# Cross-attention and feed-forward: q and k projected undivided with the weights as the stationary operand

### What is the reference?

```python
q = (layernorm(x) @ Wq)   # 32 heads          Wq 512 x 4096
k, v = ctx @ Wk, ctx @ Wv # 8 heads, repeated 4 times each
q, k = rope(q, positions), rope(k, positions)
scores = where(mask == 0, -1e9, q @ k.T / sqrt(128))
x = x + (softmax(scores) @ v) @ Wo            # Wo 4096 x 512
h = layernorm(x) @ U1 @ V1 + b1               # rank 128, 2 x 1376 wide
out = x + (silu(gate(h)) * up(h)) @ U2 @ V2 + b2
```

### What was edited?

- Units q and k are no longer divided. The 128x128 weight tile is the stationary operand and the 128 columns of transposed activations move, in f32, so q and k come out transposed. The host permutes the columns of Wq and Wk and the rows of Wo so that a tile holds the same half of the features (64) of two heads: output partitions are heads-of-a-pair x 64 features.
- The rotation works on transposed data: cosines and sines, gathered by row, are transposed and copied into a table by place. VectorE multiplies twice instead of three times, GpSimd adds with the halves swapped. The transposes of rotated q and k on TensorE and their copies on ScalarE go.
- A score is the sum of two products over 64 rows of partitions; the two heads of a pair lie in the upper and lower 64 partitions and write different PSUM banks.
- Only v and o are divided (20 pieces of two chunks each, before 34), one piece early and one late in each step. v, the probabilities and the context product are plain f32; VectorE instead of GpSimd normalises the probabilities.
- Unit order is q 2, k 1, q 3, v 1 instead of k 1, q 2, v 1, q 3; the ring has 8 weight units instead of 6 and 3 instead of 4 divided ones. The host stores the sliced first four units so that each slice is contiguous. x is fetched after the first slice.
- Output products of head s - 2 are made in step s, four chunks at a time.
- In the feed-forward the mean of the second layer norm is taken out of U1 on GpSimd beforehand, six extra TensorE products into an unused bank stand around the wait for the deviation, and the down products lag 4 chunks instead of 3.

```diff
-SPLIT = {u: 4 if u[0] == "q" else 3 for u in UNITS}
...
+SPLIT_UNITS = [u for u in UNITS if u[0] in "vo"]
+PIECES = [(u, a) for u in SPLIT_UNITS for a in (0, 2)]
+START = 2
+EARLY, LATE, DRAIN = [1] * NG, [1] * NG, 2
+WARM_START, WARM_RANK, WARM_DEV = 14, 4, 2
+RAW, PARTS, OUTS = 8, 3, 3
...
 # TensorE: projection of q and k
+    dst = QB[r % 2][:].rearrange("p (b i h q) -> p i h b q", b=B, i=2, h=2)
+    def tile(c, n, start):
+        return nc.tensor.matmul(dst[:, n // 2, n % 2], raw[:, slot(u), c, n * P:(n + 1) * P], src[:, c, :],
+                                start=start, stop=c == CHUNKS - 1, skip_group_check=True)
...
+    else:
+        pe.wait_ge(*arrived(u, 0))
+        for n in tiles:
+            for c in range(CHUNKS):
+                ins = tile(c, n, c == 0)
...
 # TensorE: scores
-    for p in range(2):
-        for b in range(B):
-            c0 = (p * B + b) * S
-            ins = nc.tensor.matmul(SB[:, c0:c0 + S], qT[:, g % 2, b, 2 * p:2 * p + 2, :]..., kT[:, g, b * S:(b + 1) * S], ...)
+    for b in range(B):
+        for i in range(2):
+            for p in range(2):
+                r = slice(p * S, (p + 1) * S)
+                ins = nc.tensor.matmul(SB[:, p, b * S:(b + 1) * S], qT[r, g % 2, b, i].rearrange("p h q -> p (h q)"),
+                                       kT[r, n, b, i, pair], start=i == 0, stop=i == 1)
...
 # VectorE: rotation
-    tt(a, q, cos, ALU.mult)
-    tt(b[:, :, 0:HALF], q[:, :, HALF:D], msin, ALU.mult)
-    tt(b[:, :, HALF:D], q[:, :, 0:HALF], sin, ALU.mult)
+    tt(t1[:, r % 2]..., q.rearrange("p (b i q) -> p b i q", b=B, q=S), cos[:, n]..., ALU.mult)
+    tt(t2[:, r % 2]..., q.rearrange("p (i h q) -> p i h q", h=2, q=S), sin[:, n]..., ALU.mult)
...
 # TensorE: context
-    for b in range(B):
-        for j, (v, p) in enumerate(((vh, pTh), (vl, pTh), (vh, pTl))):
-            ins = nc.tensor.matmul(OB[:, b, 0:GH * S], v[r, head], p[r, g % 2], start=j == 0, stop=j == 2)
+    for p in range(2):
+        for b in range(B):
+            ins = nc.tensor.matmul(OB[:, b, p * P:(p + 1) * P], v[r, head * D:(head + 1) * D],
+                                   pT[r, g % 2, p * P:(p + 1) * P], start=True, stop=True)
...
 # ScalarE, the loop (high() makes the higher halves and waits for the unit's weights)
+    for s in range(NG):
+        high(EARLY[s])
+        if s >= 1:
+            probs_by_keys(s - 1)
+        exp(s)
+        if s >= 1:
+            heads_high(s - 1)
+        high(LATE[s])
+        if s == 1:
+            values(1)
...
 # TensorE, the loop
     for s in range(NG):
         scores(s)
         if s >= 1:
             transpose_probs(s - 1)
+        if s + 2 < NG:
+            project(("q", s + 2), (0, 1))
+        if s >= NG - 2:
+            output(s - 2, (0, 1))
         if s >= 1:
             attend(s - 1)
+        if s + 2 < NG:
+            project(("q", s + 2), (2, 3))
+        if s == 0:
+            project(("k", 1))
+        if s == 1:
+            values(1)
+        if 2 <= s < NG - 2:
+            output(s - 2, (0, 1))
+        if s >= 2:
+            output(s - 2, (2, 3))
```

More of the change, by code:

```diff
@@ L50 @@
 CHUNKS = 4
-SPLIT = {u: 4 if u[0] == "q" else 3 for u in UNITS}
[L54 to L58, removed]
-NTH_SPLIT = {u: n for n, u in enumerate(SPLIT_UNITS)}
[L60 to L67, removed]
-NTH_PIECE = {piece: n for n, piece in enumerate(PIECES)}
[L69 to L80, removed]
+BY_CHUNKS = 4
+SLICED = {"q": 2, "k": 1, "v": 1, "o": 0}
+SPLIT_UNITS = [u for u in UNITS if u[0] in "vo"]
+NTH_SPLIT = {u: n for n, u in enumerate(SPLIT_UNITS)}
+PIECES = [(u, a) for u in SPLIT_UNITS for a in (0, 2)]
+NTH_PIECE = {piece: n for n, piece in enumerate(PIECES)}
+START = 2
+EARLY, LATE, DRAIN = [1] * NG, [1] * NG, 2
+WARM_START, WARM_RANK, WARM_DEV = 14, 4, 2
+RAW, PARTS, OUTS = 8, 3, 3
+INNER, LAG = 3, 4
+X_AT, MASK_AT = (0, 1), (3, 0)
+ROPES = [u for u in UNITS if u[0] in "qk"]
 NTH_ROPE = {u: n for n, u in enumerate(ROPES)}
@@ L256, in columns @@
[L256 to L276, removed]
+            pool.wait_ge(mask_in, 16)
+            nc.gpsimd.tensor_scalar(mask8[:], mask_raw[:].unsqueeze(1).to_broadcast([P, 2, B * S]), 0.0, 0.0,
+                                    ALU.is_equal, ALU.is_equal).then_inc(mask_ok, 1)
@@ new lines, in rotate @@
+            def rotate(u):
+                r = NTH_ROPE[u]
+                pool.wait_ge(rope_mul, r + 1)
+                if u[0] == "q" and u[1] >= 2:
+                    pool.wait_ge(s_full, u[1] - 1)
+                dst = (qT if u[0] == "q" else kT)[:, u[1] % 2]
+                a, b, o = (w.rearrange("p b i h q -> p b i (h q)") for w in (t1[:, r % 2], t2[:, r % 2], dst))
+                nc.gpsimd.tensor_tensor(o, a, b[:, :, ::-1, :], ALU.add).then_inc(rot_ok, 1)
+            for u in ROPES:
+                rotate(u)
@@ L328, in values, with exp @@
+            def rows_by_features():
+                act.wait_ge(xT_full, 1)
+                copy(xT[:], TQ.rearrange("p (h q) -> p h q", h=GH)).then_inc(xT_ok, 1)
             def values(i):
                 act.wait_ge(*multiplied(("v", i)))
-                copy(vh[:, i * E:(i + 1) * E], VB[i][:]).then_inc(vh_ok, 1)
+                copy(v[:, i * E:(i + 1) * E], VB[i][:]).then_inc(v_ok, 1)
+            def exp(g):
+                act.wait_ge(sm_max, g + 1)
+                if g >= 2:
+                    act.wait_ge(tp_full, g - 1)
+                for n in range(2 * B):
+                    i, c = n // B, slice(n % B * S, (n % B + 1) * S)
+                    ins = nc.scalar.activation(probs[:, g % 2, n * S:(n + 1) * S], sm[:, i, c], ACT.Exp,
+                                               bias=rmax[:, g % 2, n:n + 1], accum_out=rsum[:, g % 2, n:n + 1])
+                ins.then_inc(sm_exp, 1)
@@ L470, in _, with rope_products @@
-            msin, sin = (rope[:, D + i * HALF:D + (i + 1) * HALF].unsqueeze(1).to_broadcast([P, GH, HALF])
-                         for i in range(2))
-            def rope_products(r):
-                dve.wait_ge(*multiplied(ROPES[r]))
-                if r == 0:
-                    dve.wait_ge(rope_in, 16)
+            def rope_products(u):
+                r, n = NTH_ROPE[u], int(u[0] == "q")
+                dve.wait_ge(*multiplied(u))
+                if r < 2:
+                    dve.wait_ge(table_ok, n + 1)
@@ L505, in mask_scores, with masked @@
+            def masked(g):
                 if g == 0:
@@ new lines, in normalise, with heads_low @@
+                tt(cols, cols, rinv[:, g % 2].unsqueeze(2).to_broadcast([P, 2 * B, S]), ALU.mult).then_inc(sm_ok, 1)
+            def heads_low(g):
+                dve.wait_ge(o_high, g + 1)
+                hs, ls = (w[:, g % OUTS].rearrange("p h (b q) -> p h b q", b=B) for w in (oh, ol))
+                tt(ls, heads_out, hs.bitcast(F32), ALU.subtract).then_inc(o_low, 1)
+            dve.wait_ge(ch_ok, 1)
+            tt(cl[:], cf[:], ch[:].bitcast(F32), ALU.subtract).then_inc(cl_ok, 1)
+            dve.wait_ge(x_in, 16)
@@ new lines, in _ @@
+            step(nc.vector.bn_stats(stats[:, 0], x[:]))
+            variance(1)
+            inverse_deviation(0)
+            dve.wait_ge(scale_ok, 1)
+            nc.vector.tensor_scalar(xn[:], x[:], mv[:, 0:1], scale[:], ALU.subtract, ALU.mult).then_inc(xn_ok, 1)
+            rope_products(("k", 0))
+            low(START)
+            rope_products(("q", 0))
+            rope_products(("q", 1))
+            for s in range(NG):
+                masked(s)
+                low(EARLY[s])
+                normalise(s)
+                if s + 2 < NG:
+                    rope_products(("q", s + 2))
@@ L556, in _ @@
[L556 to L563 removed]
+                    heads_low(s - 1)
+                low(LATE[s])
+            low(DRAIN)
+            heads_low(NG - 1)
             dve.wait_ge(*multiplied(("o", NG - 2)))
@@ L599, in _ @@
         def _(pe):
-            def product(dst, u, whole, parts, steps=range(CHUNKS), first=True, last=True, cols=slice(0, E)):
-                n = SPLIT[u]
-                order = [*range(n, CHUNKS), *range(n)]
-                for i in steps:
-                    c = order[i]
-                    if c >= n:
-                        pe.wait_ge(*arrived(u, c))
-                        pairs = [(whole(c), raw[:, slot(u), c, cols])]
-                    else:
-                        if c == 0 and AT[u] < BY_CHUNKS:
-                            pe.wait_ge(xl_ok if u[0] == "q" else cl_ok, 1)
-                        pe.wait_ge(lo_ok, NTH_PIECE[u, c // 2 * 2] + 1)
-                        h, l = wh[:, pslot(u), c, cols], wl[:, pslot(u), c, cols]
-                        pairs = [(parts[0][:, c, :], h), (parts[0][:, c, :], l), (parts[1][:, c, :], h)]
-                    for j, (a, b) in enumerate(pairs):
-                        ins = nc.tensor.matmul(dst[:, cols], a, b, start=first and i == 0 and j == 0,
-                                               stop=last and i == CHUNKS - 1 and j == len(pairs) - 1)
```

(125 more changed lines are left out.)

382 lines of the change are left out of this document (154 added, 228 removed).

### What did one profiled run look like?

One profiled execution on the slowest core, in us unless ns is written; L12 is line 12 of the kernel. 1 busy time (PEld: TensorE's weight loads), 2 busy tenths in 40 slices (PEclk: granted clock), 3 DMA queues, 4 the chain that ended last, 5 costly groups with the idle time before them and its releaser, 6 DMA issues.

```text
span 120.7 us, 1601 instructions; the slowest of 8 cores (115.5 to 120.7 us)
## 1 busy us (share of the span) xinstructions
PE 103.5 (86%) x515; PEld 75.7 (63%) x515; DVE 84.3 (70%) x146; ACT 66.7 (55%) x160; POOL 25.4 (21%) x28
## 2 busy tenths in 40 slices
PE   6707999839997999899699997999899999679980
PEld 6603444414673876675577774777687788469960
DVE  0280069212499999999999999999899825942522
ACT  4241180030895763949759399395999370553520
POOL 3040000830009360504207025052200200400000
PEclk9995589986999999999999999999999999985999
DMA  2789998999999999988201973953999700000002
GB/s 38 160 147 328 354 236 92 297 428 334 318 320 334 326 328 334 339 356 301 114 5 24 339 331 62 402 231 49 347 325 367 233 0 0 0 5 0 0 0 87
DMA packets 6615, 25.02 MB, mean 207 GB/s; under 512 B 1104, under 2 KB 1584, under 8 KB 4432
## 3 DMA queue, kind: packets, MB, share of 16 engines
q1 hardware_dynamic: 6416, 24.80, 63.9%
q0 software_dynamic: 48, 0.13, 0.4%
q10 hardware_dynamic: 144, 0.00, 0.1%
HBM read 24.67 MB, written 0.26 MB: 207 GB/s over the span
## 4 chain that ended last, share of the span: by engine, by line
DVE 35%; PE 28%; DMA 12%; SPq 9%; issue 7%; ACT 7%; DVEq 0%; ACTq 0%
DVE wl L427 15%; DMA raw<-wq_d 12%; PE YB L617 9%; DVE t L427 9%; SPq L220 8%; PE QB L617 7%; ACT probs L357 5%; PE OB L785 2%; DVE sm L511 2%; DVE rmax L513 2%; DVE ol L427 2%; PE QB L792 2%; PE OB L682 1%; DVE vl L427 1%; DVE y L427 1%
## 5 line engine op out<-in xcount | busy, mean ns | idle before, releaser
L427 DVE TENSOR_TENSOR wl<-raw,wh 128x1024 fp32r<-128x1024 f32 (+1 forms) x34 | 43.3, 1298 | 9.7 <-ACT wh L288 9.7
L288 ACT ACTIVATE wh<-raw 128x1024 fp32r<-128x1024 f32 (+1 forms) x34 | 31.0, 937 | 9.0 <-DMA raw<-wq_d 8.2
L254 POOL TENSOR_TENSOR rot<-t 128x512 f32<-128x512 f32 x10 | 16.1, 1614 | 17.1 <-DVE t L427 17.1
L357 ACT ACTIVATE probs<-sm,rmax 128x64 f32<-128x64 f32 x32 | 10.8, 338 | 12.5 <-DVE rmax L513 12.5
L617 PE MATMUL QB<-wh,xh 128*128 128x512 f32 x24 | 11.1, 463 | 1.9 <-DVE wl L427 1.9
L617 PE MATMUL YB<-raw,cf 128*128 128x512 f32 x12 | 8.4, 826 | 4.6 <-DMA raw<-wk_d 4.6
L264 POOL TENSOR_TENSOR probs<-probs,rinv 128x256 f32<-128x256 f32 x8 | 4.9, 613 | 33.7 <-DVE rinv L518 33.7
L617 PE MATMUL QB<-raw,xf 128*128 128x512 f32 x16 | 9.4, 708 | 2.3 <-DMA raw<-wq_d 2.3
L617 PE MATMUL YB<-wh,oh 128*128 128x512 f32 x23 | 11.1, 481 | 0.0
L427 DVE TENSOR_TENSOR t<-QB,rope 128x256 f32<-128x256 f32 (+1 forms) x24 | 10.7, 500 | 0.0
L658 PEld LDWEIGHTS SB<-kT,qT 128*128 128x128 f32 x64 | 8.1, 191 | 3.0 <-ACT qT L288 2.4
(11 more groups left out here) (130 smaller groups left out, 191.1 us busy)
## 6 DMA issues: line engine op xcount, KB each, us to landing
raw<-wo_d SPq DMA_DIRECT2D x8, 1024.0 KB, 8.0
raw<-wq_d SPq DMA_DIRECT2D x6, 1024.0 KB, 15.9
raw<-wq_d SPq DMA_DIRECT2D x8, 256.0 KB, 11.7
v<-v_d SPq DMA_DIRECT2D x1, 1376.0 KB, 11.2
raw<-wk_d SPq DMA_DIRECT2D x4, 256.0 KB, 8.3
raw<-wv_d SPq DMA_DIRECT2D x4, 256.0 KB, 8.6
raw<-wk_d SPq DMA_DIRECT2D x1, 1024.0 KB, 15.8
raw<-wv_d SPq DMA_DIRECT2D x1, 1024.0 KB, 19.6
```

The lines of the kernel that those rows point to most:

```text
L254: nc.gpsimd.tensor_tensor(rot[:, r % 2], t1[:, r % 2], t2[:, r % 2], ALU.add).then_inc(rot_ok, 1)
L288: return nc.scalar.activation(dst, src, ACT.Copy)
L357: ins = nc.scalar.activation(probs[:, g % 2, c], sm[:, c], ACT.Exp, bias=rmax[:, g % 2, n:n + 1], accum_out=rsum[:, g % 2, n:n + 1])
L427: return nc.vector.tensor_tensor(o, a, b, op)
```

### How fast was the old version?

| what | value |
|---|---|
| time, median of 3 | 121.86 us (121.7 to 123.32) |
| span of the profiled execution, slowest core | 120.7 us |
| span of the other cores | 115.5 to 119.3 us |
| busy TensorE, VectorE, ScalarE, GpSimd | 103.5, 84.3, 66.7, 25.4 us |
| last slice of the unit q 1 landed | 26.1 us |
| masking of scores on VectorE begins, by head | 33.92, 46.49, 52.74, 60.91, 68.55, 76.71, 83.76 us (heads 0 to 6) |
| last output product ends | 102.3 us |
| DMA | 25.02 MB, 318 to 342 GB/s from 30 to 50 us |

### What did the forecast say?

It took TensorE to bound the loop: third masking near 52 us, four 7.9 us steps (31.6) and 16.5 us end the attention near 100.5 against 102.3 us; the feed-forward saves another 1 us; 119.0 us, range 114.5 to 125.

### Did it help?

The kernel now needs 2.9% less time.

The changed kernel takes 118.94 us in the median (118.45 to 128.52, 4 runs) against 122.53 us (121.7 to 123.32, 4 runs) of the kernel before on the same chip: a ratio of 0.9706, with a 95% interval of 0.9619 to 0.9792. The profiled execution took 118.72 us; its slowest core spans 116.9 us (before 120.7).

A forecast was written before the change was run, and what follows sets the result against it.

The forecast's parts named there:

- TensorE would set the step in place of VectorE: Attention loop: a VectorE step falls from 7.6 to about 6.2 us, and TensorE then sets the step.
- A TensorE step of 7.9 us: Attention loop: 3.5 + 0.9 + 0.2 + 0.5 + 2.8 us of TensorE work per step, with four output chunks in it.
- The early start is lost waiting for the unit v 1: Start: first softmax waits for the last value unit's weights, near 38 us; TensorE idles about 5 us, third masking near 52.
- The attention's end at 100.5 us: After the third masking, four steps (31.6 us) and a 16.5 us ending finish the attention near 100.5 against 102.3 us.
- One microsecond in the feed-forward from the filler products: Feed-forward: the filler products leave fewer low-clock pairs of 0.43 us, saving another 1 us.
- The way to a slower kernel: Strongest opposite case: costlier scores and attention in eight groups plus a clock fall give 129 us; slower by over 2% 0.23.
- Scores whose row halves don't overlap: Attention loop, slower case: scores over 64 rows don't overlap and cost 1.7 us in each of eight groups.
- The attention at 0.9 us a step: Attention loop, slower case: the attention costs 0.9 us; with the scores 1.2 us more in each of eight groups.
- The clock falling in the early idle time: Start, slower case: TensorE's clock falls in the early idle time, part of the way to 129 us.

### Why the time was as forecast, though not by the parts

**Main cause.** The gain of 3.6 us (122.53 to 118.94) comes mostly from the tail, all that follows the last addition of an output product (second layer norm and feed-forward), and not from the rewritten attention. On the slowest core of the profiled executions the attention ends 1.0 us earlier (102.37 to 101.36 us), and the tail is 2.75 us shorter (15.26 to 12.51 us); together they are the 3.8 us between the spans. Most of the tail's gain is one move: GpSimd's addition of the bias, 128x512, now begins after VectorE's steps to the deviation instead of beside them. With only that move and six filler products put into it, the kernel before ran at a ratio of 0.984, 1.9 us faster (1.0 to 2.8), about half of the gain. The move is in the change, but the forecast had no term for it.

How firm the two parts are differs. In a second trace of the changed kernel, on another chip, the tail took 12.51 to 12.52 us on every core again, but the attention ended at 103.1 us on the slowest core, so the 1.0 us of the attention is within what two traces of the same kernel differ by.

**TensorE would set the step in place of VectorE: confirmed.** The forecast gave VectorE 6.2 us a step, one head of the loop; between 60 and 80 us it is busy 13.96 of 20 us (19.76 before), 6.0 us in a step of 8.63. TensorE is busy 20 of 20.

**A TensorE step of 7.9 us: mis-sized, it is 8.63 us.** The kind of work was right, nearly each term was too small: the undivided q unit 3.77 us instead of 3.5, scores 1.04 instead of 0.9, transposes of the probabilities 0.37 instead of 0.2, attention 0.65 instead of 0.5; the output unit was right at 2.8. The price of 0.22 us for a product came from a run of them in the feed-forward; with q it was 3.77 / 16 = 0.236 us. Four steps took 34.5 us, not 31.6, and the same four took 31.0 us before.

**The early start is lost waiting for the unit v 1: confirmed, but for a wrong date.** ScalarE's first division in the loop is of v 1 and stands ahead of the first softmax. The forecast had the weights land near 38 us; they landed at 32.9 to 35.2 us. It took the rate of a stretch in the middle and overlooked that the first four units, now stored so that each slice of 256 KB is contiguous, come faster: with strided slices they land at 37.4 to 40.5 us and the kernel takes 124.6 to 125.0 us instead of 119.8 to 120.4. TensorE idled 4.7 us on the slowest core (forecast 5). Then its clock stood at 0.50 until about 43.5 us, which cost most of another 2.4 us and which the forecast had only in its way to a slower kernel; even so the third masking of scores on VectorE began at 50.0 us instead of 52 (52.7 before). That the place of this division gives back the start is shown by putting all division pieces of steps 0 to 3 behind the softmax: 114.4 to 114.7 us against 122.65, with neither the long gap nor the low clock. Moving only the first one shifted the idle time to the next unit (120.7 and 122.6 us).

**The attention's end at 100.5 us** (its terms 52 + 31.6 + 16.5 add up to 100.1) came out at 101.4 us on the slowest core: 2 us won at the start, 2.9 us lost in the four steps, and 16.8 us instead of 16.5 from the masking of head 6 on. Against the kernel before, the third masking came 2.7 us earlier, the four steps took 3.5 us longer, and from the masking of head 6 to the end it took 16.8 us instead of 18.6.

**One microsecond in the feed-forward from the filler products: this step failed.** Without them the tail was 0.28 us shorter, and the clock did not fall. What the tail gained instead, on the slowest core: 0.82 us up to the product of the scaled rank, with which the feed-forward's chunks begin, where VectorE's 128x1 step no longer waits for GpSimd's 128x512 addition (1.14 to 0.22 us); and 1.93 us behind it (11.12 to 9.19). Of this 1.62 us is the fall of the granted clock to 0.50 that half of the cores no longer show (11.12 against 9.50 us), and about 0.3 us the longer lag of the down products. With the addition put back beside VectorE's steps, the fillers out and the old lag, the clock fell again on six of eight cores; with only the fillers out it fell on none. The lag isn't the reason, as the clock was down before the first down product. What the early addition does to TensorE ahead of that is a longer wait for the deviation (1.07 instead of 0.34 us). But this gap alone doesn't decide it: it was there on all eight cores, and on two of them, as on four in the kernel before (1.2 us), the clock stayed up. Whether fillers alone would hold the clock with the early addition wasn't tried.

**The way to a slower kernel** had three parts. Scores whose row halves don't overlap, at 1.7 us: the 16 instructions take 1.04 us, and 1.09 us with the two products of a half one behind the other, 8.63 or 8.67 us a step, so the order had no part in it. The attention at 0.9 us a step: it took 0.65. The clock falling in the early idle time: it did, on six cores, for the 2.4 us above, and not enough for 129 us.

That the time came out at 119.0 us is in part luck. The forecast took 1.8 us for the attention and 1 us for the tail off 121.86 us; measured were 1.0 and 2.75 us on the slowest cores. The first error, 0.8 us too much, cancels half of the second, 1.75 us too little. Most of the rest is covered by the kernel before, which was slower in the comparison, 122.53 us, than the time that the forecast started from.

### What carries over to other kernels?

Work that waits for a transfer shouldn't stand in an engine's order ahead of a latency chain whose inputs are there: moving it behind took the ratio from 0.971 or 0.974 to about 0.934, more than the whole change had gained. Taking load off the limiting engine shows only as far as the next engine has room, so price the next one's step from the same kind of instruction in the same stage. A GpSimd instruction on idle time isn't free when VectorE runs a chain of tiny steps beside it, and where it delays TensorE, the clock can fall as well (six of eight cores here) and cost a second time. A forecast should have a term for every instruction that a change moves, also for one off the critical path.

### What did the runs show of the hardware that was not expected?

**A 128x1 instruction of VectorE held for 0.7 to 0.9 us.** VectorE's `refine`, a step to the deviation of the second layer norm with both inputs in SBUF, took 1.14 us in the kernel before and 0.94 us with the addition early again, beside GpSimd's 1.26 us addition, and 0.22 us in every kernel in which that addition came later. In both cases the addition had begun first (104.02 against 104.16 us, 103.29 against 103.63) and the two ended within 0.02 us of each other. The reciprocal, with one input, kept its 0.16 us inside the same addition. This agrees with the Trainium skill, "SBUF — State Buffer", section "Who interferes with whom": a VectorE instruction with two SBUF inputs contends with a GpSimd instruction that reads SBUF, and the port pair that they share is an exclusive lock.

**A granted clock of 0.81.** On the second chip, in the changed kernel without its fillers, it stood at 0.81 in every 5 us from 25 to 40 us on core 4, neither of the two levels of 1.2 and 2.4 GHz, and the steps there took up to 10 us. In the traced executions on the other chips no stretch of that loop showed it, with TensorE as busy; of the executions left out there, with two to four cores at a mean of 0.81 to 0.86 over the whole run, there is no trace. The Trainium skill, "TensorE: Matmul & The Clock Gate", section "Seeing it yourself", names a peak-current limiter of a die that sets 13/16 of the clock as a third state; the 0.81 agrees with it. The kernel before took 122.6 us on the second chip and 122.5 to 123.25 us on the others. Its attention, traced on the second chip with the two pieces of the new feed-forward, had a clock of 1.00 from 35 to 100 us on six of eight cores, where the new attention fell to 0.81 in parts on all eight. Why one chip's traces show it and the others' don't, and why the new attention more than the old, stays open.

**Slices of 256 KB with rows of 2 KB that lie 8 KB apart.** Fetching the first four units so instead of contiguously lowered the rate over the first 20 us from 256 to 199 GB/s (core 3), delayed the last v unit by 4 to 5 us (37.4 to 40.5 against 33.6 to 35.4 us) and the kernel by 4.7 us.
